# 38 products of TensorE that nobody reads, in the last chunks of a two-layer cross-attention

## The chip, the core and the metric

The kernel runs on one core of a Trainium2 chip. The core has five engines with programs of their own: TensorE (PE, matrix products and transposes into PSUM), VectorE (DVE), ScalarE (ACT), GpSimd (POOL) and SyncE (SP, which issues most transfers). They meet only at semaphores. The metric is the device time of one launch in microseconds (us), the median of several runs.

## What is computed

64 sequences of 64 tokens of width 128, and a context of the same size. Two layers follow each other. Layer 0 has self-attention joined with attention to the context, a residual, two norms and a feed-forward part; layer 1 has cross-attention with a key mask. Both have 16 heads of width 8.

```python
def layer_0(x, context):                       # x, context: 64 x 64 x 128
    q, k_self, v_self = split(ln(x, g1, be1) @ w_qkv + b_qkv)
    k_ctx, v_ctx = split(context @ w_ckv + b_ckv)
    k, v = concat(k_self, k_ctx), concat(v_self, v_ctx)
    scores = q @ k.T / sqrt(8)                 # causal over own keys, open over the context's
    x = x + softmax(scores) @ v
    hdn = ln(ln(x, g2, be2), gf, bf) @ w1 + b1
    return x + gelu(hdn) @ w2 + b2

def layer_1(x, context, key_mask):
    q = ln(x, ln_w, ln_b) @ wq.T + bq
    k, v = context @ wk.T + bk, context @ wv.T + bv
    scores = where(key_mask == 0, -1e9, q @ k.T / sqrt(8))
    return x + softmax(scores) @ v @ wo.T + bo
```

## The kernel before

The work is cut into 8 chunks of 8 sequences (512 tokens). One program per engine is written as a loop over steps `s` from -24 to 123. A step works on units of attention: a unit is one sequence of layer 0 or two sequences of layer 1, so a chunk has 8 units of layer 0 and then 4 of layer 1. `UNIT` says which step has one. Chunk 6's four units of layer 1 stand at steps 106 to 109, those of the last chunk, 7, at 112 to 115. In this text unit 107 is the unit of step 107.

A unit passes through four stages on TensorE, spread over steps: `by_query` (three steps ahead) computes scores with queries on the partitions, of which VectorE takes the maximum by query (line 1015, tile `top`); GpSimd splits it, and `top_to_rows` turns it (two steps ahead), ScalarE copies it (`top_row`, line 532); `by_key` (one step ahead) computes the scores with keys on the partitions, less the maxima, and ScalarE takes the exponential (`probs`, line 527); `values` multiplies by the values (`mixed`), which ScalarE copies to `o_t`. At even steps `to_tokens` transposes two units' `o_t` into `side`, VectorE divides by the sums (`rden`, `o_nat`), and `to_features` turns them back at two later steps of a chunk.

Between these stages the chunk's other products are put: the table `JOBS` gives each a start and a step. All of them write to one of two banks, `dense0` and `dense1`, in turn; `ORDER` is the list of all these jobs, and `open_job` waits until the job before last, which had the same bank, has been read. Those at the end that matter here:

- step 103: `x2_t`, the transposes of the last chunk's normed input of layer 1 (line 688). VectorE's norm has to be done (`s_norm["x2"]`). Its bank was that of `w2b`, the second half of the feed-forward's last product.
- step 104: `q1`, the last chunk's queries (line 693). ScalarE must have copied `x2_t`. Its bank was that of `out`, chunk 5's output.
- then ScalarE and VectorE split the queries into a high and a low part (`q1_part`), SyncE stores them to a scratch in HBM and loads them back in stacks (`q1_stack`), and `by_query` of unit 112 waits for these stacks.

Each engine runs its program in order. On TensorE a step is: `by_query(s + 3)`, `by_key(s + 1)`, `values(s)`, `top_to_rows(s + 2)`, and the jobs of the step (`dense`), with the transposes of `side` ahead of them. `spread` and `identity_b` are constant bf16 matrices made at the start.

## Time and profile before

| | us |
|---|---|
| three timed runs | 438.78, 441.09, 445.85 |
| median | 441.09 |
| the profiled execution's own time | 438.31 |
| its span, first to last instruction | 436.0 |
| mean granted clock of TensorE, share of full | 0.945 |
| TensorE busy | 372.3 |
| VectorE busy | 294.7 |
| ScalarE busy | 262.4 |

The times of rows are those of one profiled execution, counted from its first instruction. The granted clock is the share of 2.4 GHz that TensorE was given: 1.00 is 2.4 GHz, 0.50 is 1.2 GHz, and a value between is a stretch with both. A matrix product's time in a row is from its start to the modelled end of its results, so that products in a row overlap. Several rows of one line that stand together in the program are merged, with their count behind an x. Idle time of an engine counts only where others wait for what comes behind it.

### The profile page before, as it was taken

The numbers are of one execution on the slowest core, as the hardware profiler recorded it, in microseconds if no ns is written. First come the engines' busy times: TensorE is split into PE (matmuls) and PEld (weight loads), VectorE is DVE, ScalarE is ACT, GpSimd is POOL, SyncE is SP. The second block draws the span as 40 slices with busy tenths as digits, with TensorE's granted clock in tenths as the row PEclk, the third lists the DMA queues.
The fourth block names the chain that finished last, engine by engine and source line by source line (L and its number), as shares of the span: only waits on it lengthen the run. The fifth ranks groups of instructions, "written<-read, shape, count | busy, mean of one in ns | idle before, by whom it ended". The sixth has DMA issues, their size and how long they took to land.

```text
span 436.0 us, 20285 instructions
## 1 busy us (share of the span) xinstructions
PE 372.3 (85%) x8885; PEld 269.9 (62%) x8885; DVE 294.7 (68%) x738; ACT 262.4 (60%) x459; POOL 140.0 (32%) x207
## 2 busy tenths in 40 slices
PE   3658978898799999999899999999898899586775
PEld 2336747574567676867586757676776586453654
DVE  6535977558757985699569956994598468706252
ACT  2468743854675678466856685667566856342552
POOL 7100454116411751165106610661066007302000
PEclk9956996999999999999999999999999999878599
DMA  6653333414342343153515251425112201310201
GB/s 182 221 185 106 93 129 91 117 35 152 115 134 88 123 135 117 35 172 88 155 54 167 84 162 34 155 62 167 39 51 90 65 3 28 100 49 27 75 3 50
DMA packets 43511, 42.88 MB, mean 98 GB/s; under 512 B 4744, under 2 KB 35928, under 8 KB 43424
## 3 DMA queue, kind: packets, MB, share of 16 engines
q1 hardware_dynamic: 41972, 39.87, 30.0%
q8 instruction: 70, 1.15, 1.1%
q0 software_dynamic: 624, 1.26, 1.0%
q10 hardware_dynamic: 828, 0.46, 0.4%
q14 instruction: 17, 0.14, 0.1%
HBM read 23.65 MB, written 17.83 MB: 95 GB/s over the span
## 4 chain that ended last, share of the span: by engine, by line
PE 57%; DVE 18%; ACT 11%; issue 6%; POOL 5%; DMA 1%; ACTq 1%; DVEq 0%; POOLq 0%
PE dense L693 14%; PE dense L716 7%; DVE top L1015 6%; PE mixed L879 5%; PE key L849 5%; PE key L840 4%; PE side L912 3%; ACT probs L527 3%; PE dense L698 3%; PE mixed L887 2%; PE query L799 2%; PE query L807 2%; PE dense L706 2%; ACT L527 2%; PE dense L688 2%
## 5 line engine op out<-in xcount | busy, mean ns | idle before, releaser
L527 ACT ACTIVATE probs<-key 128x1024 f32<-128x1024 f32 x96 | 98.4, 1025 | 70.0 <-PE key L849 46.1
L1015 DVE TENSOR_REDUCE top<-query 128x8 f32<-128x1024 f32 (+1 forms) x96 | 116.9, 1218 | 20.4 <-PE query L807 17.1
L466 POOL TENSOR_TENSOR top<-top 128x8 bf16<-128x8 f32 (+1 forms) x96 | 20.5, 215 | 186.8 <-DVE top L1015 186.5
L849 PE MATMUL key<-top_row,spread 48*64 48x128 bf16 x1536 | 47.6, 222 | 3.5 <-ACT top_row L532 3.3
L459 POOL TENSOR_TENSOR rstd_x<-var_eps_x,half 128x4 f32<-128x4 f32 x24 | 24.5, 1021 | 70.5 <-DVE var_eps_x L977 70.5
L879 PE MATMUL mixed<-probs,v 128*32 128x128 f32 x1024 | 41.2, 279 | 0.0
L840 PE MATMUL key<-q_stack,k_stack 48*64 48x128 f16 x1024 | 39.5, 219 | 0.0
L548 ACT COPY o_t<-mixed 128x256 f32<-128x256 f32 x96 | 35.3, 368 | 6.3 <-PE mixed L887 4.3
L693 PE MATMUL dense<-normed_ft,w 128*128 128x512 f32 x64 | 34.2, 663 | 5.1 <-ACT normed_ft L568 5.1
L849 PEld LDWEIGHTS key<-top_row,spread 48*64 48x64 bf16 x1536 | 32.8, 107 | 6.0 <-ACT probs L527 5.0
L1005 DVE SCALAR_TENSOR_TENSOR k_part<-dense,cols,k_part 128x512 f16<-128x512 f32 x16 | 12.0, 751 | 32.3 <-ACT k_part L565 32.3
L912 PE MATMUL side<-cst,o_t 128*128 128x128 f32 x192 | 32.2, 292 | 0.7 <-ACT mix_t L555 0.7
L833 PE MATMUL key<-hide_query,own_keys 64*64 64x512 bf16 x128 | 25.2, 391 | 8.1 <-ACT probs L527 7.9
L716 PE MATMUL dense<-w,hidden 128*128 128x128 f32 x256 | 31.3, 276 | 0.6 <-ACT hidden L614 0.6
L879 PEld LDWEIGHTS mixed<-probs,v 128*32 128x32 f32 x1024 | 24.1, 109 | 12.4 <-issue 8.0
L840 PEld LDWEIGHTS key<-q_stack,k_stack 48*64 48x64 f16 x1024 | 31.3, 107 | 0.1
L716 PEld LDWEIGHTS dense<-w,hidden 128*128 128x128 f32 x256 | 29.8, 192 | 1.1 <-ACT hidden L614 0.8
L532 ACT COPY top_row<-mixed 128x128 bf16<-128x128 bf16 x96 | 26.9, 280 | 5.6 <-PE mixed L900 5.6
L614 ACT ACTIVATE hidden<-dense,cols 128x512 f32<-128x512 f32 x32 | 21.1, 682 | 12.1 <-PE dense L693 12.1
L799 PE MATMUL query<-hide_key,eye_query 64*64 64x256 bf16 x256 | 20.0, 303 | 8.2 <-DVE top L1015 8.0
L807 PE MATMUL query<-k_stack,q_stack 48*64 48x128 f16 x1024 | 26.8, 222 | 0.2 <-issue 0.2
L799 PEld LDWEIGHTS query<-hide_key,eye_query 64*64 64x64 bf16 x256 | 7.4, 105 | 30.7 <-DVE top L1015 15.8
(120 smaller groups left out, 788.4 us busy)
## 6 DMA issues: line engine op xcount, KB each, us to landing
k_stack<-scratch_k SPq DMA_DIRECT2D x64, 96.0 KB, 2.2
q_stack<-scratch_q SPq DMA_DIRECT2D x64, 96.0 KB
scratch_k<-k_part SPq DMA_DIRECT2D x8, 512.0 KB, 2.8
scratch_k<-k_part SPq DMA_DIRECT2D x16, 256.0 KB, 2.6
scratch_q<-q_part SPq DMA_DIRECT2D x16, 256.0 KB, 2.7
k_stack<-scratch_k SPq DMA_DIRECT2D x64, 48.0 KB
x_in<-in_x SPq DMA_DIRECT2D x8, 256.0 KB, 4.6
scratch_q<-q_part SPq DMA_DIRECT2D x16, 128.0 KB, 2.5
```

The lines of the kernel that those rows point to most:

```text
L527: nc.scalar.activation(probs[u.number % 2][:].rearrange("p h q -> p (h q)"), key[:].rearrange("p h x -> p (h x)"), ACT.Exp, scale=SCALE).t ...
L532: nc.scalar.copy(top_row[u.number % 2][:], turned).then_inc(s_row, 1)
L548: nc.scalar.copy(dst, src).then_inc(s_o_t, 1)
L693: nc.tensor.matmul(b[:], w, src[:], start=True, stop=True).then_inc(s_done[name], 1)
L716: ins = nc.tensor.matmul(b[:, n * D:(n + 1) * D], hidden[:, f, n * P:(n + 1) * P], w2[:, f, :], start=(f == 0), stop=(f == FC - 1))
L799: nc.tensor.matmul(query[T * n:T * n + T, h].rearrange("p (a k) -> p a k", a=A2)[:, :, 0:T], eye_query[rows, n], hide_key[rows].unsqueeze( ...
L807: ins = nc.tensor.matmul(query[T * n:T * n + T, h, a * P:(a + 1) * P], q_stack[c % 2][rows, a, n, b * T:(b + 1) * T], k_stack[c % 2][rows, ...
L840: nc.tensor.matmul(key[T * n:T * n + T, h, a * P:(a + 1) * P], k_stack[c % 2][rows, a, b, T * n:T * n + T], q_stack[c % 2][rows, a, :, b * ...
L849: ins = nc.tensor.matmul(key[T * n:T * n + T, h, a * P:(a + 1) * P], spread[u.layer][rows, A2 * h + a, T * n:T * n + T], top_row[u.number ...
L879: ins = nc.tensor.matmul(mixed[32 * j:32 * j + 32, P * a:P * a + P], v0[c % 2][:, b, 2 * p:2 * p + 2].rearrange("p s w -> p (s w)"), pr[:, ...
L912: ins = nc.tensor.transpose(side[:, n * P:(n + 1) * P], o_t[s // 2 % 2 - 1][:, n].rearrange("p b q -> p (b q)"), identity)
L1015: nc.vector.tensor_reduce(maxima, query[:].rearrange("p h x -> p (h x)").rearrange("p (a k) -> p a k", a=w), AX_X, ALU.max, negate=True).t ...
```

## The change

A new function on TensorE, `keep_busy(n)`, issues n matrix products of `identity_b` (128x128, bf16, as weights) with the first 512 columns of `spread0`, into the bank of the next job. Nobody reads them, and the next job writes over them. Ahead of them it waits for the semaphore that this job will wait for. It is called at seven places of the last chunks:

- 14 products before `x2_t` of chunk 7 (step 103) and 4 before its `q1` (step 104), ahead of these jobs' own waits;
- 8 before `by_query` of unit 112, the first of chunk 7 (step 109);
- 3 before `by_key` of units 108, 109, 114 and 115 (steps 107, 108, 113 and 114, after step 103, where a `by_key` but no `by_query` is due).

```diff
--- before.py
+++ after.py
@@ -682,6 +682,15 @@
                     pe.wait_ge(s_read[old], 1 if old == "out_a" else old_c + 1)
                 return dense_bank[BANK[name, c]]
 
+            def keep_busy(n):
+
+
+                old, old_c = ORDER[len(started) - 2]
+                pe.wait_ge(s_read[old], 1 if old == "out_a" else old_c + 1)
+                for _ in range(n):
+                    nc.tensor.matmul(dense_bank[BANK[ORDER[len(started)]]][:], identity_b[:],
+                                     spread[0][:, 0:4].rearrange("p n k -> p (n k)"), start=True, stop=True)
+
             def transposes(name, c, src):
                 b = open_job(name, c)
                 for n in range(TILES):
@@ -768,11 +777,15 @@
                 for c in job_due("k1", s):
                     product("k1", c, w_t[:, 1, :], ctx_t[c % 3])
                 for c in job_due("x2_t", s):
+                    if c == LAST:
+                        keep_busy(14)
                     pe.wait_ge(s_norm["x2"], c + 1)
                     transposes("x2_t", c, normed_2)
                 for c in job_due("v0a", s):
                     values_of_0("v0a", c, 0)
                 for c in job_due("q1", s):
+                    if c == LAST:
+                        keep_busy(4)
                     pe.wait_ge(s_read["x2_t"], c + 1)
                     product("q1", c, w_t[:, 0, :], normed_2t)
                 for c in job_due("v0b", s):
@@ -932,7 +945,11 @@
                     pe.wait_ge(s_spread, 2)
                     pe.wait_ge(s_clear_dve, N_DVE_CLEARS)
                 if s + 3 in UNIT:
+                    if s + 3 == L1[LAST]:
+                        keep_busy(8)
                     by_query(UNIT[s + 3])
+                elif s + 1 in UNIT and s > X2[LAST] + 20:
+                    keep_busy(3)
                 if s + 1 in UNIT:
                     by_key(UNIT[s + 1])
                 dense_first(s)
```

TensorE's program around steps 103 and 104, before. `L716` is the feed-forward's last product, `L818` is `by_query`, `L688` the transposes of `x2_t`, `L900` is `top_to_rows` and `L693` the product `q1`:

```order
L716 MATMUL dense<-w,hidden 128x128 x16
L698 MATMUL dense<-w_t,mix_t 128x128 x4
L818 MATMUL query<-k_stack,q_stack 64x64 x32
L688 MATMUL dense<-cst,normed 128x128 x4
L818 MATMUL query<-k_stack,q_stack 64x64 x32
L900 MATMUL mixed<-identity_b,top 32x128 x2
L693 MATMUL dense<-normed_2t,w_t 128x512
```

And with the change, where each of these lines has moved down in the file (L716 to L725, L818 to L831, L688 to L697, L900 to L913, L693 to L702), and `L691` is `keep_busy`:

```order
L725 MATMUL dense<-w,hidden 128x128 x16
L707 MATMUL dense<-w_t,mix_t 128x128 x4
L831 MATMUL query<-k_stack,q_stack 64x64 x32
L691 MATMUL dense<-spread,identity_b 128x512 x14
L697 MATMUL dense<-cst,normed 128x128 x4
L831 MATMUL query<-k_stack,q_stack 64x64 x32
L913 MATMUL mixed<-identity_b,top 32x128 x2
L691 MATMUL dense<-spread,identity_b 128x512 x4
L702 MATMUL dense<-normed_2t,w_t 128x512
```

The first 14 stand between the scores of unit 106 and the transposes, and 4 stand right ahead of `q1`.

The place of steps 107 to 109, before. `L849` and `L859` are `by_key`, `L887` is `values`, `L912` the transposes of `to_tokens`:

```order
L900 MATMUL mixed<-identity_b,top 32x128 x2
L849 MATMUL key<-top_row,spread 64x128 x16
L859 MATMUL key<-q_stack,k_stack 64x128 x16
L887 MATMUL mixed<-probs,v 32x64 x16
L900 MATMUL mixed<-identity_b,top 32x128 x2
L849 MATMUL key<-top_row,spread 64x128 x16
L859 MATMUL key<-q_stack,k_stack 64x128 x16
L887 MATMUL mixed<-probs,v 32x64 x16
L912 MATMUL side<-cst,o_t 128x128 x4
L818 MATMUL query<-k_stack,q_stack 64x64 x32
L887 MATMUL mixed<-probs,v 32x64 x16
```

And with the change (`L862` and `L872` are `by_key`, `L900` is `values`, `L925` is `to_tokens`):

```order
L913 MATMUL mixed<-identity_b,top 32x128 x2
L691 MATMUL dense<-spread,identity_b 128x512 x3
L862 MATMUL key<-top_row,spread 64x128 x16
L872 MATMUL key<-q_stack,k_stack 64x128 x16
L900 MATMUL mixed<-probs,v 32x64 x16
L913 MATMUL mixed<-identity_b,top 32x128 x2
L691 MATMUL dense<-spread,identity_b 128x512 x3
L862 MATMUL key<-top_row,spread 64x128 x16
L872 MATMUL key<-q_stack,k_stack 64x128 x16
L900 MATMUL mixed<-probs,v 32x64 x16
L925 MATMUL side<-cst,o_t 128x128 x4
L691 MATMUL dense<-spread,identity_b 128x512 x8
L831 MATMUL query<-k_stack,q_stack 64x64 x32
L900 MATMUL mixed<-probs,v 32x64 x16
```

Three come ahead of the key scores of units 108 and 109 each, and 8 ahead of the query scores of unit 112.

## Rows read from the trace of the kernel before

**Rows 1.** Page: busy time by engine; TensorE's granted clock in 40 slices.

```profile
PE 372.3 (85%) x8885; PEld 269.9 (62%) x8885; DVE 294.7 (68%) x738; ACT 262.4 (60%) x459; POOL 140.0 (32%) x207
...
PEclk9956996999999999999999999999999999878599
```

**Rows 2.** Chain that ended last, in order: start us, us, what.

```profile
397.56 1.15 DVE top L1015
...
401.58 0.69 ACT q_part L565
402.29 1.28 ACT L527
403.58 1.02 ACT probs L527
```

**Rows 3.** Timeline of TensorE: start us, us, instruction, in brackets idle time before and releaser.

```profile
369.44 1.12 PE L693 MATMUL dense<-normed_2t,w_t 128*128 128x512 f32 x2
...
393.96 0.45 PE L818 MATMUL query<-k_stack,q_stack 49*64 49x64 f16 x32
...
397.62 0.98 PE L688 MATMUL dense<-cst,normed 128*128 128x128 f32 x4 [3.22 <-DVE normed L983]
...
398.75 0.64 PE L818 MATMUL query<-k_stack,q_stack 49*64 49x64 f16 x32 [0.15 <-DVE top L1015]
...
399.55 1.94 PE L693 MATMUL dense<-normed_2t,w_t 128*128 128x512 f32 x2
...
404.31 0.45 PE L818 MATMUL query<-k_stack,q_stack 49*64 49x64 f16 x32 [1.83 <-DVE top L1015]
...
404.91 0.64 PE L849 MATMUL key<-top_row,spread 48*64 48x128 bf16 x16 [0.15 <-ACT top_row L532]
...
407.86 0.64 PE L849 MATMUL key<-top_row,spread 48*64 48x128 bf16 x16 [0.78 <-ACT top_row L532]
...
410.82 0.64 PE L849 MATMUL key<-top_row,spread 48*64 48x128 bf16 x16 [0.78 <-ACT top_row L532]
...
412.82 1.12 PE L912 MATMUL side<-cst,o_t 128*128 128x128 f32 x4
...
413.87 0.64 PE L818 MATMUL query<-k_stack,q_stack 49*64 49x64 f16 x32
...
422.33 0.42 PE L849 MATMUL key<-top_row,spread 48*64 48x128 bf16 x16 [1.01 <-ACT top_row L532]
...
424.73 0.42 PE L849 MATMUL key<-top_row,spread 48*64 48x128 bf16 x16 [0.40 <-ACT top_row L532]
...
425.89 0.65 PE L912 MATMUL side<-cst,o_t 128*128 128x128 f32 x4
```

**Rows 4.** Windows: stretch, length, busy time by engine, PEclk, DMA share, GB/s.

```profile
394.00:397.00 3.00, 0.40 (x33) 0.29 (x32) 2.32 (x12) 0.00 (x0) 1.01 (x1) 1.00 0.09 26
398.00:401.00 3.00, 2.85 (x39) 1.31 (x37) 1.92 (x2) 1.04 (x2) 1.31 (x3) 0.50 0.02 5
401.00:404.00 3.00, 1.48 (x67) 0.83 (x66) 1.63 (x2) 2.38 (x3) 0.00 (x0) 0.96 0.24 84
405.00:414.00 9.00, 7.45 (x210) 5.96 (x211) 1.07 (x2) 4.53 (x8) 0.22 (x1) 0.50 0.17 47
```

**Rows 5.** Instructions by line: minimum/median/maximum ns, first and last start, form.

```profile
L833 PE MATMUL key<-hide_query,own_keys x128: 377/378/631, 39.5 to 360.4; 64*64 64x512 bf16 x128
...
L818 PEld LDWEIGHTS query<-k_stack,q_stack x1024: 102/110/155, 135.9 to 419.8; 49*64 49x64 f16 x171
L818 PE MATMUL query<-k_stack,q_stack x1024: 192/193/259, 135.9 to 419.9; 49*64 49x64 f16 x171
```

**Rows 6.** Windows, the traffic that fills the stacks.

```profile
408.00:409.00 1.00, 1.00 (x40) 0.83 (x40) 0.00 (x0) 0.02 (x1) 0.00 (x0) 0.50 0.65 186
409.00:410.00 1.00, 1.00 (x34) 0.77 (x31) 0.00 (x0) 1.00 (x1) 0.00 (x0) 0.50 0.04 12
```

**Rows 7.** Timeline of VectorE at the first query scores of chunk 7.

```profile
414.71 1.21 DVE L1015 TENSOR_REDUCE top<-query 128x16 f32<-128x1024 f32 x1
```

## The prediction

> **What bounds the kernel now.** I read the page first: TensorE is the busiest engine, 85% of the span, and its clock row shows full speed nearly everywhere except in the first tenth and in the last sixth, where tenths of 8, 7, 8 and 5 stand [rows 1]. So I looked at the end, at the chain that ended last, at TensorE's own instructions in order of time, and at the granted clock by stretch. The reader is to see three things in them. First, the end is a relay. The last chunk's norm ends on VectorE, a reduction over the first scores by query follows, then the scores of unit 107, the query product, ScalarE's copy of it, a table load, an exponential and the scores by key [rows 2]. TensorE has a link in it several times and idles between them: 3.22 us before the transposes at 397.62, 1.83 us before the query scores at 404.31, 0.78 us before two of the key scores, 1.01 and 0.40 us before two late ones [rows 3]. Second, the granted clock follows the idling. It is 1.00 from 394 to 397, 0.50 (1.2 GHz instead of 2.4) from 398 to 401, 0.96 from 401 to 404, and 0.50 again from 405 to 414 [rows 4]. Third, this costs time, because here TensorE is on the relay: the query product took 1.94 us at 399.55 where the same product of chunk 6 took 1.12 us [rows 3]. All names like unit 107 are the step numbers of the schedule.
>
> **The change, part by part.** It adds 14 + 4 + 3 + 3 + 8 + 3 + 3 = 38 products and removes nothing. The semaphore in front of each group is one that the next product into the same bank waits for anyway, and its readers (additions on VectorE, ScalarE's copy) lie several steps back, so I cost the waits at nothing.
>
> *Price of one.* No unread 128x128 by 512 bf16 product stands in the trace. The nearest rows: a bf16 product of 512 columns takes 377 ns at its shortest and 631 ns at its longest, one of 64 columns 192 and 259 ns [rows 5]. The difference, for 448 more columns, is 185 ns at the full clock and 372 ns at the half: 0.41 and 0.83 ns a column, so 0.21 us or 0.425 us for 512 columns streamed behind each other. Bounds: not under 0.1 us (the weights of 64 columns alone take about that, 102 ns at least [rows 5]), not over 0.38 us (the whole latency at the full clock). I take 0.21, since products in a row overlap all but their columns. The Trainium skill (TensorE: Matmul & The Clock Gate, "Back-to-back issue gap") gives about 131 ns for a product of 512 columns in a stream of weight loads and products. By that page the 14 would cover only 1.8 us, and the groups of 4 and 8 would cost 1.0 us less than below; no row here shows products that fast.
>
> *The 14 before the transposes.* 14 x 0.21 = 2.9 us, in an idle time of 3.22 us: hidden behind VectorE's norm, at the clock of 1.00 that rows show there [rows 3, 4]. At the half clock they would take 5.95 us and make the transposes 2.7 us late; with TensorE busy on the feed-forward products before, I don't expect that. What they buy: the clock should not fall near 398. The transposes get faster, but the scores of unit 107 can't start before VectorE's reduction ends (397.56 + 1.15 = 398.71 [rows 2]), so that saves nothing by itself.
>
> *The 4 before the query product.* Before, the scores of unit 107 start at 398.75 and the product at 399.55, 0.8 us later, with both at the half clock [rows 3]. At the full clock I estimate 0.6 us (the scores take 0.45 us instead of 0.64, the rest shrinks alike), so 399.35. Four products make that 399.35 + 0.84 = 400.2. The product then takes 1.12 instead of 1.94 us: it ends at 401.3 instead of 401.49. Gain 0.2 us; without the four it would be 1.0.
>
> *The relay to the keys.* Copy, table load and exponential on ScalarE (401.58 to 404.6) don't depend on TensorE's clock [rows 2]. The 0.2 us go through, and the key scores of unit 107 start at 404.7 instead of 404.91.
>
> *Three units of chunk 6.* From key scores to key scores a unit takes 407.86 - 404.91 = 2.95 us and 410.82 - 407.86 = 2.96 us at the half clock, and 424.73 - 422.33 = 2.40 us at the full one [rows 3]. From the last key scores to the end of the four side transposes it is 412.82 + 1.12 - 410.82 = 3.12 us at the half clock and 425.89 + 0.65 - 424.73 = 1.81 us at the full one. If the clock stays up, the gain is 0.55 + 0.55 + 1.3 = 2.4 us. But the idle 1.83 us at 404.31 stays: no filler is placed there, and there the clock fell in the trace [rows 3, 4]. If it falls again for one unit, 0.55 us of the 2.4 is lost.
>
> *The 3 + 3 before key scores of units 108 and 109.* At the full clock 0.63 us in a wait of about 1.01 us (the late unit's): hidden, by ScalarE's exponential and copies. At the half clock 1.28 us in a wait of 0.78 us: 0.5 us each on the path.
>
> *The 8 before the first query scores of chunk 7.* These have no cover. The stacks that they are meant to wait for have landed: the DMA traffic of their fill stops before 410 (share 0.65 from 408 to 409, 0.04 after [rows 6]), while the scores start at 413.87 [rows 3], because TensorE comes to them only then. Before, 0.77 us passed between the end of the side transposes (413.94) and VectorE's reduction of those scores (414.71 [rows 7]), filled by VectorE's division. Now 8 x 0.21 = 1.7 us and the scores' 0.45 us come in between, from 0.07 us before the end of the transposes: 2.1 us. Cost 1.35 us. At the half clock it is 3.4 + 0.64 - 0.07 = 4.0 us, cost 3.25 us.
>
> *The 3 + 3 of chunk 7.* Before unit 114's key scores the wait of 1.01 us hides them; before unit 115's it is 0.40 us, so 0.2 us comes on the path.
>
> **Sum,** against the profiled execution's 438.31 us (span 436.0). Clock up from 394 to the end: -0.2 - 2.4 + 1.35 + 0.2 = -1.05 us. Clock down for one unit after 404: one interval not gained (+0.55) and one group of three at the half clock (+0.5): 0.0. I take the middle toward the better, -0.7 us: 437.6 us for an execution like the profiled one. The three timed runs have 438.78, 441.09 and 445.85 us, so the profiled execution lies at the fast end and their median 2.8 us above it. 437.6 and 441.09 - 0.7 = 440.4 have 439.0 as their middle, which I forecast.
>
> Why the runs of one kernel differ so much bears on the range. The clock rises and falls at moments that rows can't tie to an instruction of the kernel alone: an idle time of 1.83 us was followed by a fall, and one of 3.22 us too. A stretch of 10 us at the half clock costs 1.85 us by the units above (2 x 0.55 and part of the 1.3). The Trainium skill (TensorE: Matmul & The Clock Gate, "What's actually happening") says that the activity monitor doesn't start anew with the kernel, so that the same kernel meets it at different points. The runs' spread agrees with that but doesn't prove it.
>
> **Rivals.** In terms of an execution of 438.31 us.
>
> *Forecast:* the first gap's fill holds the clock, and the 4 and the 8 eat more than half of the gain: 436.3 to 438.3. Chance 0.50.
>
> *More is kept up than this trace shows:* in other executions the clock also falls between 415 and 430, where TensorE waits by turns, and fillers of chunk 7 prevent that. One unit kept at the full clock is 0.55 us, and the last key scores to side transposes 1.3 us; with -1.05 that is about -3: 435.3. For it: the waits of 1.01 and 0.40 us are there [rows 3]. Against it: the profiled execution ran them at full speed without help. Chance 0.12.
>
> *Slower: the fillers are the path.* The clock falls at 404 as before and stays low over the units of chunk 6, since the wait at 404.31 isn't filled. Then -0.2 + 0.5 + 0.5 and no gain in the units; if the clock is up again by the side transposes, -1.3 + 1.35 + 0.2 makes +1.05 (439.4); if not, +3.25 + 0.2 makes +4.25 (442.6). It decides at whether the clock is at the half level when the group of 8 starts. For it: the fall there in the trace [rows 4]. Against it: fillers before the key scores leave TensorE less idle than before, and so the clock should rise sooner. Chance 0.28.
>
> *The change doesn't do what it says:* unread products don't hold the clock, it falls at 398 as before. The 4 then cost 1.7 us in front of the query product, and with the rest as in the +1.05 case less the 0.2 not gained, it is about +3: 441.3. Against it: the row from 394 to 397 shows the full clock after ordinary products, and a product of which nobody reads the result is no other work for TensorE. Chance 0.05.
>
> *Cheap fillers:* if a product streams in 0.13 us, which is the page's rule above (0.08 us less than by the rows), 12 on the path cost 1.0 us less: -1.05 - 1.0 = -2.05, 436.3. Against it: no two rows of 512 columns stand closer than their columns allow. Chance 0.05.
>
> **The numbers.** Cases from -3 to +4.3 us around the two starting points 438.3 and 441.1 reach from 435.3 to 445.4. I leave out the ends that need a bad case and a slow sample together: 434.8 to 443.0, 439.0 likeliest. 2% of the time is 8.8 us, about what a measurement of this kernel can tell from no change, and the whole part of the kernel that the change touches is 40 us long with at most 5 us of clock losses in it; so within 2% has 0.96, faster 0.02, slower 0.02. The sign alone I give 0.67 for faster.
>
> **What would show it.** Right: the clock at 1.00 from 394 through 404; 14 fillers in some 3.0 us ahead of transposes that still start near 397.6; the query product in about 1.1 us, starting at 400.2; key scores 2.4 us apart; the 8 fillers directly behind the side transposes with nothing waited for, and VectorE's reduction some 2 us after those. Wrong: the query scores of chunk 7 waiting for a DMA (then the 8 are hidden and the gain is up to 1.35 us larger); transposes that start after 398 (fillers too dear); a clock at 0.50 when the 8 run.

## The result and the profile after

The changed kernel's median is 438.45 us over 20 runs (434.46 to 442.28), against 440.6 us for the kernel before over 20 runs beside it (435.82 to 446.02). The ratio is 0.9956 with a 95% interval of 0.9935 to 0.9977: 1.9 us faster, clear of the noise, and within 2%. The forecast was 439.0 us. Ratios here and below are taken from the runs within 1.5% of the fastest of their kernel.

The page of the kernel after: span, busy time by engine, TensorE's granted clock in 40 slices.

```profile
span 437.2 us, 20354 instructions
...
PE 377.0 (86%) x8916; PEld 271.4 (62%) x8923; DVE 294.5 (67%) x738; ACT 262.0 (60%) x459; POOL 139.7 (32%) x207
...
PEclk9968995999999999999999999999999999869899
```

The slices that read 8, 7, 8, 5 before now read 8, 6, 9, 8 [rows 1]. By stretches (start and end, length, busy time by engine, then PEclk, DMA share, GB/s):

```profile
395.00:406.00 11.00, 8.20 (x191) 4.60 (x191) 7.56 (x20) 4.19 (x6) 2.88 (x5) 1.00 0.19 62
407.00:409.00 2.00, 1.67 (x40) 1.20 (x37) 0.20 (x1) 1.56 (x3) 0.21 (x1) 0.50 0.35 101
410.00:436.00 26.00, 19.41 (x588) 13.58 (x583) 9.37 (x15) 10.99 (x22) 0.86 (x4) 1.00 0.08 22
```

The clock holds at 1.00 to 406 and again from 410; there is one short stretch at 0.50 around 408, where the kernel before had nine microseconds of it from 405 to 414 and three more from 398 to 401 [rows 4].

TensorE's timeline after (start us, us, instruction, idle time before and its releaser). L691 is `keep_busy`, L697 the transposes, L702 the query product, L831 the scores by query, L862 the scores by key, L925 the side transposes. Of most groups of fillers the first product has no record, so that 14 read x13 with "issue" in front.

```profile
396.01 2.97 PE L691 MATMUL dense<-spread,identity_b 128*128 128x512 bf16 x13 [0.16 <-issue]
399.06 0.66 PE L697 MATMUL dense<-cst,normed 128*128 128x128 f32 x4
...
400.97 0.81 PE L691 MATMUL dense<-spread,identity_b 128*128 128x512 bf16 x3 [0.16 <-issue]
401.62 1.02 PE L702 MATMUL dense<-normed_2t,w_t 128*128 128x512 f32 x2
...
405.47 0.44 PE L831 MATMUL query<-k_stack,q_stack 49*64 49x64 f16 x32 [1.83 <-DVE top L1032]
406.06 0.59 PE L862 MATMUL key<-top_row,spread 48*64 48x128 bf16 x16 [0.15 <-ACT top_row L532]
...
409.51 0.43 PE L862 MATMUL key<-top_row,spread 48*64 48x128 bf16 x16
...
411.83 0.42 PE L862 MATMUL key<-top_row,spread 48*64 48x128 bf16 x16 [0.27 <-ACT top_row L532]
...
412.99 0.66 PE L925 MATMUL side<-cst,o_t 128*128 128x128 f32 x4
413.69 1.67 PE L691 MATMUL dense<-spread,identity_b 128*128 128x512 bf16 x7
415.30 0.45 PE L831 MATMUL query<-k_stack,q_stack 49*64 49x64 f16 x32
...
423.48 0.58 PE L862 MATMUL key<-top_row,spread 48*64 48x128 bf16 x16 [0.26 <-ACT top_row L532]
...
425.94 0.42 PE L862 MATMUL key<-top_row,spread 48*64 48x128 bf16 x16
```

The reader is to see five things. The 13 recorded fillers take 2.97 us, with the unrecorded one 3.2 us, and end with the norm: the transposes start at 399.06, right behind the norm's end at 399.01. The query product takes 1.02 us instead of 1.94, but starts 2.6 us behind the norm instead of 2.0 [rows 3], since four fillers stand in front of it. The wait of 1.83 us at 405.47 is as it was, and after it the clock fell. Then the key scores follow each other in 3.45, 2.32 us. And the 8 fillers stand directly behind the side transposes, with VectorE waiting for the scores behind them (timeline of VectorE, the reduction of unit 112's and unit 113's scores):

```profile
415.81 1.23 DVE L1032 TENSOR_REDUCE top<-query 128x16 f32<-128x1024 f32 x1 [1.31 <-PE query L831]
417.60 1.22 DVE L1032 TENSOR_REDUCE top<-query 128x16 f32<-128x1024 f32 x1 [0.56 <-PE query L831]
```

From the norm's end (399.01 here, 397.57 before) to the end of the span it is 38.2 us here and 38.4 us before, so this pair of executions differs by 0.2 us only. The 1.9 us are a difference over many executions, and the clock is not the same in all of them. The mean granted clock of a run has a median of 0.961 in the runs of the changed kernel and of 0.936 to 0.940 in the three sets of runs of the kernel before that stand beside the experiments; the two profiled executions have 0.961 and 0.945.

### The profile page after: what moved, and what is told of

Read it like the earlier page. It is cut to its first block, busy times and chain, and to the rows that moved or that the text cites. A ratio compares the mean times of both kernels' runs of the same rounds, so it can differ in the third digit from the quotient of the medians.

```text
span 437.2 us, 20354 instructions
## 1 busy us (share of the span) xinstructions
PE 377.0 (86%) x8916; PEld 271.4 (62%) x8923; DVE 294.5 (67%) x738; ACT 262.0 (60%) x459; POOL 139.7 (32%) x207
## 4 chain that ended last, share of the span: by engine, by line
PE 57%; DVE 18%; ACT 12%; issue 6%; POOL 5%; DMA 1%; ACTq 1%; DVEq 0%; POOLq 0%
PE dense L702 14%; PE dense L725 7%; PE mixed L892 6%; DVE top L1032 5%; PE key L862 5%; PE key L853 4%; PE side L925 3%; ACT probs L527 3%; PE dense L707 3%; PE query L812 2%; PE query L820 2%; ACT L527 2%; PE dense L697 2%; PE mixed L900 2%; DVE normed_f L1000 2%
## 5 line engine op out<-in xcount | busy, mean ns | idle before, releaser
L862 PE MATMUL key<-top_row,spread 48*64 48x128 bf16 x1536 | 48.1, 222 | 2.6 <-ACT top_row L532 2.4
L702 PE MATMUL dense<-normed_ft,w 128*128 128x512 f32 x64 | 34.2, 664 | 5.1 <-ACT normed_ft L568 5.1
L862 PEld LDWEIGHTS key<-top_row,spread 48*64 48x64 bf16 x1536 | 33.1, 107 | 6.6 <-ACT probs L527 2.7
L925 PE MATMUL side<-cst,o_t 128*128 128x128 f32 x192 | 31.7, 289 | 0.7 <-ACT mix_t L555 0.7
L725 PE MATMUL dense<-w,hidden 128*128 128x128 f32 x256 | 31.3, 276 | 0.6 <-ACT hidden L614 0.6
L725 PEld LDWEIGHTS dense<-w,hidden 128*128 128x128 f32 x256 | 29.8, 192 | 1.1 <-ACT hidden L614 0.8
```

The lines of the kernel that those rows point to most:

```text
L702: nc.tensor.matmul(b[:], w, src[:], start=True, stop=True).then_inc(s_done[name], 1)
L725: ins = nc.tensor.matmul(b[:, n * D:(n + 1) * D], hidden[:, f, n * P:(n + 1) * P], w2[:, f, :], start=(f == 0), stop=(f == FC - 1))
L862: ins = nc.tensor.matmul(key[T * n:T * n + T, h, a * P:(a + 1) * P], spread[u.layer][rows, A2 * h + a, T * n:T * n + T], top_row[u.number ...
L925: ins = nc.tensor.transpose(side[:, n * P:(n + 1) * P], o_t[s // 2 % 2 - 1][:, n].rearrange("p b q -> p (b q)"), identity)
```

## Experiments

The kernels ran in three sets, each on one chip beside the same runs of the kernel before: e1 to e4 (median before 440.77 us), e5 to e8 (441.39 us) and e9 to e12 (440.3 us). Ratios are to these. Kernels of different sets are compared through their ratios, which is less sure. "Clock" is the median over runs of the mean granted clock; the changed kernel has 0.961.

| | runs | median us | ratio | 95% interval | clock |
|---|---|---|---|---|---|
| e1_only_14 | 12 | 439.56 | 0.9982 | 0.9949 to 1.0015 | 0.940 |
| e2_without_8 | 12 | 438.98 | 0.9991 | 0.9956 to 1.0027 | 0.957 |
| e3_without_4 | 12 | 437.11 | 0.9944 | 0.9908 to 0.998 | 0.957 |
| e4_hidden_only | 12 | 438.66 | 0.9958 | 0.9922 to 0.9994 | 0.949 |
| e5_gap_7 | 6 | 435.22 | 0.9828 | 0.9767 to 0.9889 | 0.971 |
| e6_feed_forward | 6 | 435.98 | 0.9845 | 0.9788 to 0.9902 | 0.970 |
| e8_double_14 | 10 | 442.02 | 0.9988 | 0.994 to 1.0037 | 0.952 |
| e9_gap_no_8 | 12 | 437.67 | 0.994 | 0.9902 to 0.9977 | 0.956 |
| e10_feed_forward_alone | 12 | 438.19 | 0.997 | 0.9937 to 1.0002 | 0.943 |
| e11_all_waits | 6 | 434.46 | 0.987 | 0.9823 to 0.9917 | 0.974 |

e7_tiny_8 and e12_unread_transposes have one execution each (437.64 and 441.18 us). Where a single execution's parts are compared, distances are taken from the end of the last chunk's norm on VectorE, since what lies ahead of it differs by the clock's falls elsewhere.

### Which groups pay

**e1_only_14.** All groups but the first taken out.

```diff
                 for c in job_due("q1", s):
-                    if c == LAST:
-                        keep_busy(4)
...
-                    if s + 3 == L1[LAST]:
-                        keep_busy(8)
                     by_query(UNIT[s + 3])
-                elif s + 1 in UNIT and s > X2[LAST] + 20:
-                    keep_busy(3)
```

> Only the first group is left: 14 products before the last chunk's transposes, no other filler (24 of the 38 taken out). My theory, fillers behind the norm are hidden and hold the clock at 1.00 until the wait of 1.83 us before the query scores of unit 109, while those before the query product and the first scores of chunk 7 are on the path: against the kernel before, the query product is 0.9 us shorter and starts no later, so about -1.0 us from there, and -1 to -2 us in the units; ratio 0.992 to 0.997. The rival, that the groups of 3, 4 and 8 are what holds the clock through units 106 to 109: the clock falls after 404 for three units as before and the ratio is 0.997 to 1.000. The rival that unread products don't hold the clock: it falls within 4 us after the products, ratio 1.000.

Ratio 0.9982 (0.9949 to 1.0015). The windows of its profile (columns as above):

```profile
391.00:407.00 16.00, 12.99 (x259) 9.16 (x257) 8.91 (x21) 5.25 (x8) 2.88 (x5) 1.00 0.14 43
408.00:417.00 9.00, 7.05 (x199) 5.54 (x199) 1.46 (x3) 3.62 (x8) 0.00 (x0) 0.50 0.13 36
...
422.00:431.00 9.00, 8.09 (x218) 6.27 (x210) 1.45 (x2) 5.00 (x9) 0.22 (x1) 0.50 0.01 2
```

The 14 hold the clock over the norm and the query product: 1.00 from 391 to 407. Then it falls behind the unfilled wait of 1.61 us (404.30 to 405.91) and stays low over the units of chunk 6, and falls a second time over those of chunk 7. So in this execution unread products hold the clock where they stand, and not further on. My 0.992 to 0.997 was too good.

**e2_without_8.**

```diff
                 if s + 3 in UNIT:
-                    if s + 3 == L1[LAST]:
-                        keep_busy(8)
                     by_query(UNIT[s + 3])
```

> The changed kernel without the 8 products before the first query scores of chunk 7, all else as changed. My theory: they are on the path, so that from the end of the side transposes to the reduction of those scores it is 0.8 us again instead of 2.2, 1.3 us less, ratio to the kernel before about 0.993. The rival, that those scores then wait for the stacks' transfer: they start when it has landed and only part of it is gained. The rival, that the 8 are what keeps the clock up in chunk 7: the clock falls somewhere between 415 and 430 and the gain is given back, ratio 0.995 to 0.997.

Ratio 0.9991 (0.9956 to 1.0027), where I expected 0.993: no gain shows; the interval overlaps with the changed kernel's. TensorE's timeline has something that I hadn't expected (L831 are the scores of unit 112 and, further down, 113, L900 the values of unit 109, and the first row the key scores of unit 109):

```profile
410.49 0.42 PE L862 MATMUL key<-top_row,spread 48*64 48x128 bf16 x16
...
412.23 0.45 PE L831 MATMUL query<-k_stack,q_stack 49*64 49x64 f16 x32
412.61 0.30 PE L900 MATMUL mixed<-probs,v 128*32 128x64 f32 x3
413.98 0.64 PE L900 MATMUL mixed<-probs,v 128*32 128x64 f32 x29 [1.07 <-issue]
...
414.93 0.45 PE L831 MATMUL query<-k_stack,q_stack 49*64 49x64 f16 x32
```

The scores come early as I expected. The first reduction starts 14.4 us behind the norm instead of 16.8; 1.0 us of this is the clock, which stayed up over chunk 6's units here, and 1.4 us are the 8. But three products into the values TensorE idles 1.07 us with no releaser. What stands behind, the scores of unit 113 too, loses part of what was won. Neither of my rivals had this. How much of it is left is worked out under e9_gap_no_8.

**e3_without_4.** The two lines `if c == LAST: keep_busy(4)` before the query product out.

> The changed kernel without the 4 products before the query product. My theory: they are on the path, 0.85 us; the product starts 0.8 us earlier and all that follows does, ratio to the kernel before 0.993 to 0.994. The rival, that they hide behind ScalarE's copy of the transposes: the product starts at the same distance from the norm's end as in the changed kernel, and the ratio stays 0.9955.

Ratio 0.9944 (0.9908 to 0.998). The interval holds my 0.993 to 0.994 and the rival's 0.9955, so the ratio doesn't decide; the profile does. In it the query product starts 1.74 us behind the norm's end (398.77 and 397.03) instead of 2.61, 0.87 us earlier, which is four fillers. They are on the path of this stretch.

**e4_hidden_only.** Left are the 14 and the 3 + 3 of chunk 6.

```diff
-                    if s + 3 == L1[LAST]:
-                        keep_busy(8)
                     by_query(UNIT[s + 3])
-                elif s + 1 in UNIT and s > X2[LAST] + 20:
+                elif s + 1 in UNIT and X2[LAST] + 20 < s < L1[LAST]:
                     keep_busy(3)
```

(and the 4 out)

> Only the fillers that stand in a wait at the full clock: the 14 before the transposes and 3 each before the key scores of units 108 and 109 (20 of 38). My theory: as the changed kernel less 0.85 us for the 4, 1.3 us for the 8 and 0.2 us for the last 3, so 2.3 us under it, ratio to the kernel before about 0.990. The rival, that the groups taken out are needed for the clock: it falls in chunk 7 or stays at the half level over units 107 to 109, ratio 0.995 to 0.998.

Ratio 0.9958 (0.9922 to 0.9994). My 0.990 lies outside, and the rival's 0.995 to 0.998 holds it. Its profile has an idle time of 1.33 us without a releaser in the values of unit 109, like e2_without_8, and the clock falls in chunk 7 (from 420 to 427):

```profile
411.36 0.31 PE L898 MATMUL mixed<-probs,v 128*32 128x64 f32 x7
413.00 0.55 PE L898 MATMUL mixed<-probs,v 128*32 128x64 f32 x25 [1.33 <-issue]
```

The 8 and the late threes were not a loss of 1.5 us, then. The median clock of the runs is 0.949, against 0.957 in e3_without_4, which has these groups: this speaks for their giving their time back by the clock, but the two ratios can't be told apart.

### What the 8 products cover

**e7_tiny_8.** The 8 products keep their number and lose their length.

```diff
-            def keep_busy(n):
+            def keep_busy(n, cols=4 * P):
...
-                        keep_busy(8)
+                        keep_busy(8, 4)
```

> The changed kernel, but the 8 products before the first scores of chunk 7 have 4 columns instead of 512: the same number of instructions, nearly no time (some 0.2 us in all instead of 1.7). It tests where the 1.07 us go that TensorE idled in e2_without_8 without a releaser, behind the third product of the values of unit 109. Theory, TensorE had run out of fetched instructions: the idle time is there again, about 1 us, and stands 16 instructions (8 weight loads and 8 products) nearer in the program, that is in the query scores of unit 112 and not in the values. The rival, that it is a wait of the values for a semaphore or of the bank: the idle time stays behind the third product of the values. The rival, that it was an accident of that execution: no idle time over 0.3 us there.

One execution, 437.64 us. TensorE's timeline:

```profile
412.52 0.34 PE L691 MATMUL dense<-spread,identity_b 128*128 128x4 bf16 x8
412.79 0.41 PE L831 MATMUL query<-k_stack,q_stack 49*64 49x64 f16 x28
414.18 0.22 PE L831 MATMUL query<-k_stack,q_stack 49*64 49x64 f16 x4 [0.97 <-issue]
```

The idle time is back, 0.97 us, and it stands before the last 4 products of the scores. In e2_without_8 it stood behind the first 3 of the values. From the one place to the other it is 4 + 3 = 7 records, where 8 products with 8 weight loads had been put in ahead. e4_hidden_only has 4 products fewer ahead of the place than e2_without_8, and there the idle time stands 4 records later, behind the first 7 of the values. So the idle time stands at a place in the instruction stream, and not at a wait.

**e9_gap_no_8** gives the same by another shift. It is e5_gap_7 (below) without the 8: 4 products fewer and 7 more than e2_without_8 ahead of that place.

> The kernel of e5_gap_7 without its 8 products before the first scores of chunk 7. The theory after e2_without_8 and e7_tiny_8, that TensorE runs out of fetched instructions there when nothing delays it: it idles 1.0 to 1.4 us without a releaser behind those scores, about what the 8 products take less 0.4 us, and may lose the clock in chunk 7; no gain over e5_gap_7, ratio 0.985 to 0.993. The first theory, that the 8 are simply on the path and cost 1.35 us: ratio 0.978 to 0.981.

Ratio 0.994 (0.9902 to 0.9977), above my 0.985 to 0.993, against 0.9828 with the 8. TensorE's timeline, from the key scores of unit 109, and the first two reductions of chunk 7 on VectorE:

```profile
406.65 0.42 PE L860 MATMUL key<-top_row,spread 48*64 48x128 bf16 x16
...
408.40 0.45 PE L829 MATMUL query<-k_stack,q_stack 49*64 49x64 f16 x32
410.14 0.65 PE L898 MATMUL mixed<-probs,v 128*32 128x64 f32 x32 [1.30 <-issue]
```

```profile
409.24 1.22 DVE L1030 TENSOR_REDUCE top<-query 128x16 f32<-128x1024 f32 x1
411.60 1.23 DVE L1030 TENSOR_REDUCE top<-query 128x16 f32<-128x1024 f32 x1 [1.15 <-PE query L829]
```

1.30 us of idle time, now ahead of the first of the values: three records earlier than in e2_without_8, and three more products (7 - 4) had been put in ahead.

What do the 8 cost, then? A distance from the norm would mix in what happens ahead of them: an idle time of 0.78 us without a releaser in the values of unit 108 of this execution (404.53 to 405.31) stands ahead of their place, and e5_gap_7, which has the 8, has one of 0.53 us there. So I take distances from the start of the key scores of unit 109. From there on e9_gap_no_8 differs from e5_gap_7 by the 8 alone, and e2_without_8 from the changed kernel. The clock is at 1.00 over every stretch in the table, in us:

| | the 8 | reduction of unit 112 | of unit 113 | key scores of unit 115 |
|---|---|---|---|---|
| changed kernel | yes | 3.98 | 5.77 | 14.11 |
| e5_gap_7 | yes | 3.98 | 5.77 | (the clock fell) |
| e2_without_8 | no | 2.58 | 4.94 | 13.41 |
| e9_gap_no_8 | no | 2.59 | 4.95 | 13.79 |

The 8 cost 1.4 us at the first reduction, 0.8 us at the second, and 0.3 to 0.7 us at the last key scores. The idle time takes a good part of the difference back, but not all. Yet the runs of e9_gap_no_8 are slower than those of e5_gap_7, by intervals that don't meet (12 and 6 runs, in two sets), and their median clock is 0.956 against 0.971. The profiled execution of e9_gap_no_8, at 433.36 us and 0.976, is the fastest of its 12. So what the 8 give back seems to be the clock in other executions; no trace shows where.

What is it that TensorE lacks there? In the traffic of e2_without_8 there is, from 411.2 to 413.5, one packet of 16 KB, of the queue that brings instructions:

```profile
DMA packets 1, 0.02 MB, mean 7 GB/s; under 512 B 0, under 2 KB 0, under 8 KB 0
## 3 DMA queue, kind: packets, MB, share of 16 engines
q8 instruction: 1, 0.02, 2.6%
```

The page counts 70 such packets in the kernel before for 8885 products with as many weight loads, so one for about 254 instructions. In e2, e4, e7 and e9 one ends 1.3 to 1.5 us before TensorE goes on. It is the same elsewhere: after 340 us the 14 traces have 24 idle times of TensorE of 0.4 us or more without a releaser, and each ends 1.2 to 1.7 us behind such a packet's end. And in e2 and in e9, from the idle time in the values of unit 108 to that at unit 109, there are 124 products, with their loads 248 instructions, about one packet's. The kernel before has such an idle time too, in the values of an earlier unit of layer 1, and the kernel after a longer one at the same place:

```profile
373.89 0.30 PE L887 MATMUL mixed<-probs,v 128*32 128x64 f32 x2 [0.40 <-issue]
```

```profile
376.08 0.30 PE L900 MATMUL mixed<-probs,v 128*32 128x64 f32 x2 [1.22 <-issue]
```

I read this as TensorE running out of instructions: at the full clock it goes through its small products faster than the packets come, and 8 long ones take 1.7 us of its time for 16 instructions, so that the next are there when it gets to them. That the idle time moves with the instruction count is shown three times; that the packet is what ends it, is inferred from the times.

### Filling more waits

**e5_gap_7.** The 4 out, and 7 products into the wait of 1.83 us.

```diff
                 if s + 3 in UNIT:
+                    if s + 3 == L1[LAST - 1] + 3:
+                        keep_busy(7)
                     if s + 3 == L1[LAST]:
```

> Of the changed kernel the 4 before the query product go, and 7 products come into the wait of 1.83 us before the query scores of unit 109 (7 x 0.216 = 1.5 us), so that TensorE is kept busy through the exponential's table load. Theory: this was the place where the clock fell in the kernel before and in the changed one (at 404.6 and 406.2), and with it filled the clock stays at 1.00 from the norm to the end of the units of chunk 6: exponentials 2.3 us apart throughout, 1 us less than with the 4 alone gone; ratio to the kernel before 0.989 to 0.993. The rival, that the fall comes from what went before and not from this wait: it falls there just the same, 0.994 to 0.996. The rival, that the 7 are late behind the table load and push the scores: ratio over 0.996.

Ratio 0.9828 (0.9767 to 0.9889), median 435.22 us, better than my 0.989 to 0.993. Against e3_without_4, which lacks the 7 alone (0.9944, 0.9908 to 0.998), the intervals don't meet: this wait was worth filling. The size is less sure: there are six runs, and the medians alone divide to 0.986. The profiled execution was the slowest of them (441.96 us); its windows still show the clock at 1.00 over the whole of chunk 6's units:

```profile
392.00:422.00 30.00, 25.56 (x615) 16.93 (x618) 14.37 (x28) 11.91 (x21) 3.53 (x8) 1.00 0.13 38
423.00:426.00 3.00, 2.67 (x68) 1.75 (x60) 1.08 (x1) 1.56 (x3) 0.21 (x1) 0.50 0.00 0
```

The four profiled executions with this wait filled (e5, e6, e9, e11) keep 1.00 over chunk 6's units. Of the nine that come to the unfilled wait with the clock up, seven lose it between the wait's end and 1.7 us behind it: the kernels before and after, e1, e3, e4, e8 and e12. Two don't lose it, e2_without_8 and e7_tiny_8, though their programs up to this point are the changed kernel's. Here are the windows of e2_without_8; e7_tiny_8 has 1.00 from 392 to 434:

```profile
392.00:430.00 38.00, 31.20 (x882) 21.38 (x881) 17.68 (x34) 16.20 (x30) 3.96 (x10) 1.00 0.10 31
```

So the wait doesn't make the clock fall each time. How long it stays down goes with the threes before the key scores of units 108 and 109: 3 to 4 us in the four executions that have them (after, e3, e4, e8), about 10 us in the three that don't (before, e1, e12).

**e6_feed_forward.** e5_gap_7 and three groups ahead of the last chunk's feed-forward, 18 products.

```diff
+                    if s == V1[LAST]:
+                        keep_busy(10)
                     to_features(s)
...
                 for c in job_due("f_t", s):
+                    if c == LAST:
+                        keep_busy(4)
...
                 for c in job_due("w1_0", s):
+                    if c == LAST:
+                        keep_busy(4)
```

> The kernel of e5_gap_7 with three more groups ahead of the last chunk's feed-forward, where TensorE also waits and the clock falls (377.3 in the kernel before, 378.9 in the changed one): 10 products before the last transposes of chunk 5's second side job, 4 before the transposes of the feed-forward's input, 4 before its first product. Theory: the eight products of the feed-forward's first half take 4 us instead of 6.4 us, and the time from the feed-forward's norm to the next norm falls from 17.6 us to 14.8 us; 2.5 us under e5_gap_7, ratio to the kernel before 0.983 to 0.987. The rival, that ScalarE's four exponentials with their table load become the bound there: under 1 us of gain, ratio 0.989 to 0.992.

Ratio 0.9845 (0.9788 to 0.9902). In its profile the eight products of the feed-forward take 4.07 us, in that of the changed kernel 6.47 us:

```profile
383.69 4.07 PE L702 MATMUL dense<-normed_ft,w 128*128 128x512 f32 x8
```

```profile
383.49 6.47 PE L702 MATMUL dense<-normed_ft,w 128*128 128x512 f32 x8 [0.93 <-ACT normed_ft L568]
```

From the feed-forward's norm to the next it is 14.8 us instead of 17.6, as expected. But the ratio is not under e5_gap_7's; with five or six runs each the intervals can't tell 2.5 us apart. That this part is 2.8 us shorter is shown; that the whole gains by it, is not.

**e10_feed_forward_alone.** Only these 18 products, none of the 38.

> Only the 10 + 4 + 4 products ahead of the last chunk's feed-forward, none of the change's 38. Theory: the time from the feed-forward's norm to the next norm is 14.8 us as in e6_feed_forward instead of 17.5, 2.7 us less, and behind it the clock falls at the unfilled waits of 3.2 and 1.8 us as in the kernel before, so the rest takes 38 to 39 us: ratio 0.992 to 0.995. The rival, that the earlier fill changes where the clock falls and saves the rest too: ratio under 0.990.

Ratio 0.997 (0.9937 to 1.0002), above my 0.992 to 0.995. The stretch between the norms takes 14.76 us, but then the clock falls in the unfilled wait of 3.22 us and stays at 0.50 for 16 us, longer than at the end of any other execution here, and the rest takes 38.2 us:

```profile
374.00:394.00 20.00, 15.64 (x119) 10.07 (x118) 8.80 (x36) 7.26 (x12) 2.02 (x2) 1.00 0.23 69
395.00:411.00 16.00, 13.21 (x338) 9.41 (x337) 5.18 (x5) 8.72 (x14) 1.88 (x5) 0.50 0.17 52
```

**e11_all_waits.** e6_feed_forward and 1, 2 and 3 products more before the scores of units 113 to 115.

```diff
                     if s + 3 == L1[LAST]:
                         keep_busy(8)
+                    if s + 3 > L1[LAST]:
+                        keep_busy(s + 3 - L1[LAST])
```

> The kernel of e6_feed_forward with 1, 2 and 3 more products before the scores by query of units 113, 114 and 115, in waits of 0.4, 0.6 and 0.8 us. In e5_gap_7 and e6_feed_forward the clock fell between 416 and 423, in these units. Theory: with them it stays at 1.00 until the end of the last units, 21.4 us from the reduction of the first scores to the end instead of 22.7 and 23.1; ratio to the kernel before 0.980 to 0.984. The rival, that the fall comes just the same, since VectorE's reductions pace these units and TensorE is idle between them anyway: ratio as e6_feed_forward, 0.984 to 0.986.

Ratio 0.987 (0.9823 to 0.9917), short of my 0.980 to 0.984; median 434.46 us (431.38 to 435.2), with the kernel before at 440.3: the lowest median and the lowest slowest run of all. In its profile the clock is at 1.00 from the feed-forward until 2 us before the end:

```profile
377.00:428.00 51.00, 43.01 (x932) 27.65 (x938) 20.58 (x42) 23.00 (x41) 4.74 (x11) 1.00 0.17 51
```

From the norm to the end it is 36.7 us, 1.5 less than in the changed kernel. Its interval lies under 1 and under that of the changed kernel (0.9935 to 0.9977). It can't be told from e5_gap_7 by these runs.

### The price of one, and what counts as work

**e8_double_14.** 28 instead of 14.

> The changed kernel with 28 instead of 14 products before the last chunk's transposes. It measures the price of one where nothing hides it: by the rows 0.216 us each, 28 make 6.0 us, of which 3.1 us lie in the wait; the transposes start 2.9 us later than 0.05 us after the norm, and with the clock as before the ratio is about 0.9955 + 0.0066 = 1.002. The rival, cheap products of 0.131 us: 3.7 us, and 0.5 us late, ratio 0.997.

Ratio 0.9988 (0.994 to 1.0037).

```profile
396.59 5.99 PE L691 MATMUL dense<-spread,identity_b 128*128 128x512 bf16 x27 [0.16 <-issue]
402.42 0.60 PE L697 MATMUL dense<-cst,normed 128*128 128x128 f32 x4
```

27 recorded products take 5.99 us; less the latency of the last (0.38 us [rows 5]) 26 intervals of 0.216 us. The transposes start 2.8 us behind the norm's end (402.42 and 399.60) instead of 0.05, so 14 more cost 2.8 us. The ratio shows 1.4 us of it (0.9988 against 0.9956), and its interval holds the rest, as it holds my 1.002. The Trainium skill's 131 ns for such a product (TensorE: Matmul & The Clock Gate, "Back-to-back issue gap") isn't what this stream does.

**e12_unread_transposes.** e1_only_14 with 28 transposes of the f32 identity for the 14 products.

```diff
-                    nc.tensor.matmul(dense_bank[BANK[ORDER[len(started)]]][:], identity_b[:],
-                                     spread[0][:, 0:4].rearrange("p n k -> p (n k)"), start=True, stop=True)
+                    nc.tensor.transpose(dense_bank[BANK[ORDER[len(started)]]][:, 0:P], identity, identity)
```

> The kernel of e1_only_14 with 28 transposes of the f32 identity in place of the 14 products, about the same time (28 x 0.107 = 3.0 us by the side transposes of the trace). Theory: work of TensorE is work, and the clock stays at 1.00 through the wait and the query product as in e1_only_14. The rival, which the Trainium skill gives (TensorE: Matmul & The Clock Gate, Part 4: PE-mode transpose), that transposes don't count as the array being busy: the clock falls within the wait or right behind it, and the query product takes 1.9 us.

```profile
398.46 3.28 PE L691 MATMUL dense<-cst 128*128 128x128 f32 x28
401.75 0.66 PE L696 MATMUL dense<-cst,normed 128*128 128x128 f32 x4
...
403.43 1.12 PE L701 MATMUL dense<-normed_2t,w_t 128*128 128x512 f32 x2
```

```profile
392.00:408.00 16.00, 13.03 (x246) 10.57 (x245) 8.46 (x21) 5.76 (x9) 2.88 (x5) 1.00 0.14 43
409.00:418.00 9.00, 7.45 (x218) 5.83 (x212) 1.24 (x4) 4.20 (x8) 0.22 (x1) 0.50 0.15 47
```

28 transposes in 3.28 us, and the clock stays at 1.00 over them, over the query product (1.12 us) and to 408. Then it falls as in e1_only_14. In the two executions that leave this wait of 3.2 us unfilled (before, e10) the clock falls near its end. In this execution transposes of f32 hold it as products do. The rule of the Trainium skill that the expectation names (TensorE: Matmul & The Clock Gate, Part 4: PE-mode transpose) says otherwise, and the measurement decides, as far as one execution can.

## Why the prediction was right, and where it wasn't

**The price of one.** Predicted 0.21 us at the full clock from rows of other shapes; e8_double_14 has 0.216 us.

**The 14.** Predicted hidden, and the clock held. Shown by the profiles: in all eleven executions that have these products, the wait of 3.2 us passes at 1.00, and in the two that leave it unfilled (before, e10) the clock falls near its end.

**The 4.** Predicted cost 0.84 us of a gain of 1.0, product at 400.2 on the scale of before, 2.6 us behind the norm. Measured 2.61 us, and 0.87 us less without them (e3_without_4).

**The units of chunk 6.** Predicted: the wait at 404.31 isn't filled, and the clock may fall there for one unit. It did (the row at 409.51 stands 3.45 us behind 406.06, and the next 2.32 us behind that). With it filled the clock didn't fall in four executions of four. Unfilled it fell in seven of nine, so the wait is where the clock is lost, but it isn't enough by itself.

**The 8.** Predicted cost 1.35 us. At the first reduction it is 1.40 us: the step was right as far as it went. It lacked what comes behind. Without the 8 TensorE idles 1.0 to 1.3 us for want of something that isn't a semaphore or a transfer of the kernel's data, so that the second reduction gains 0.8 us and the last key scores 0.3 to 0.7 us. The trace of the kernel before had such an idle time (0.40 us at 373.89), and I passed over it. And by the clocks of the runs the 8 may give back more than they cost, which the prediction had at nothing.

**The last threes.** Predicted cost 0.2 us. In the profile after the key scores of unit 115 come 2.46 us behind those of unit 114 (425.94 and 423.48), before 2.40 us, so under 0.1 us. Whether they hold the clock in chunk 7 is open: it falls there in e1 and e4, which lack them, and also in e3, e5, e6 and e8, which have them, and it holds in the kernel before, e10 and e12, which have none.

**The sum.** For an execution in which the clock falls for one unit after 404 the sum was 0.0 us. The profiled pair is this case, and from the norm to the end it has -0.2 us. For the runs as a whole -0.7 us was forecast, less than half of the -1.9 us measured. The term that was mis-sized is what the clock gives back. It was taken from one trace with a mean clock of 0.945, where the runs of the kernel before have a median of 0.936 to 0.940 and those of the changed kernel 0.961. Which falls are missing in which runs, the traces can't say. That the forecast time of 439.0 us was near the measured 438.45 is in part luck: half of the distance to the runs' median had been added by hand.

**The rivals.** Slower didn't come: the clock fell at the unfilled wait, but it was up again before the 8 ran. "More is kept up than this trace shows" is what the clocks of the runs point to, with a smaller gain than its 3 us. "Cheap fillers" is refuted by e8_double_14, "the change doesn't do what it says" by e1_only_14.

## What to carry to other kernels

Where the clock of TensorE falls in a wait and the work behind the wait is on the path, unread products that end with the wait are worth their place; those ahead of work that is ready cost their time (the 4). Fill all waits of the stretch: at the one of 1.8 us that the change left open the clock fell in seven profiled executions of nine, and in none of the four that filled it. Take the cost of a group from rows that start right ahead of it, not from a point far back. And when work is moved forward, look whether the engine has its next instructions by then: an idle time without a releaser may be waiting there. One profiled execution is not the median of the runs; the mean granted clock of every run tells where it lies.

## What was new about the hardware

An idle time of TensorE of 0.97 to 1.33 us without a releaser, at a fixed place of the instruction stream, that moved by 7 records when 8 products were put in ahead, by 3 when 3 were, and by 4 the other way when 4 were taken out; ahead of its end, by 1.3 to 1.5 us, the end of a packet of 16 KB of the instruction queue. And the clock: 16 us at 0.50 in e10_feed_forward_alone although TensorE was busy for 13.2 of them, against 3 to 4 us in the kernel after; and the same wait of 1.83 us in the same program with a fall in one execution and none in two others.
